# First tile of a fused vision-transformer block: another way for its rows into SBUF, and another moment for a clearing

**Profiler page.** The page is one execution under the profiler, slowest core; times in us unless marked ns, Lnnn a source line. Parts: engine busy times, 40 slices in busy tenths (PEclk is TensorE's granted clock), DMA queues, the critical chain, the costliest instruction groups (busy, mean ns, idle before and its releaser), DMA issues.

```text
span 1141.2 us, 21212 instructions
## 1 busy us (share of the span) xinstructions
PE 1047.2 (92%) x7392; PEld 560.1 (49%) x7392; DVE 841.5 (74%) x1608; ACT 513.2 (45%) x833; POOL 589.0 (52%) x517
## 2 busy tenths in 40 slices
PE   0786859999999999999999999999999994999998
PEld 0574334555555555554555555554545543455453
DVE  8997668687776868677776968677786837776765
ACT  5344474454546354454536354454546443222221
POOL 0554345474757456473756456474646543545441
PEclk9999788999999999999999999999999995999999
DMA  3577360433243242424233241433233076232211
GB/s 99 189 243 278 122 133 20 87 81 90 34 112 52 60 74 77 88 45 116 34 77 56 88 74 50 83 77 84 39 105 62 33 203 258 93 131 91 106 43 74
DMA packets 145436, 110.13 MB, mean 97 GB/s; under 512 B 112496, under 2 KB 131056, under 8 KB 145392
## 3 DMA queue, kind: packets, MB, share of 16 engines
q1 hardware_dynamic: 145392, 109.56, 35.5%
HBM read 51.85 MB, written 31.59 MB: 73 GB/s over the span
## 4 chain that ended last, share of the span: by engine, by line
PE 42%; DVE 24%; POOL 15%; issue 12%; ACT 4%; DMA 1%; SPq 1%; POOLq 0%; DVEq 0%; ACTq 0%
PE bank L451 23%; PE bank L644 13%; POOL s_work L1417 8%; PE bank L442 4%; POOL s_work L1426 4%; DVE s_work L1013 3%; DVE s_work L1168 3%; DVE s_weights L997 2%; POOL s_work L1421 2%; DVE s_work L1138 2%; ACT s_work L781 1%; ACT s_work L799 1%; DVE s_work L1145 1%; DVE s_work L1018 1%; PE bank L531 1%
## 5 line engine op out<-in xcount | busy, mean ns | idle before, releaser
L451 PE MATMUL bank<-s_weights,s_work 128*128 128x512 f16 x3072 | 693.9, 381 | 6.0 <-DVE s_work L1026 5.6
L451 PEld LDWEIGHTS bank<-s_weights,s_work 128*128 128x128 f16 x3072 | 294.1, 98 | 340.9 <-DVE s_work L1026 6.4
L1417 POOL TENSOR_TENSOR s_work<-s_work 128x512 f32<-128x512 f32 x240 | 310.0, 1292 | 100.2 <-ACT s_work L799 88.3
L799 ACT ACTIVATE s_work<-s_work 128x512 f32<-128x512 uint16 x256 | 178.5, 716 | 131.1 <-POOL s_work L1417 74.9
L644 PE MATMUL bank<-s_weights 128*128 128x512 f16 x672 | 147.5, 379 | 0.0
L774 ACT ACTIVATE s_work<-s_work 128x512 f32<-128x512 f32 x64 | 40.4, 631 | 163.7 <-POOL s_work L1421 163.7
L1057 DVE SCALAR_TENSOR_TENSOR s_work<-bank,s_work 64x512 f16<-64x512 f32 x64 | 44.1, 689 | 84.8 <-ACT s_work L745 84.3
L644 PEld LDWEIGHTS bank<-s_weights 128*128 128x128 f16 x672 | 65.7, 98 | 76.1
L1421 POOL TENSOR_TENSOR s_work<-s_work 128x512 f32<-128x512 f32 x64 | 66.7, 1042 | 67.8 <-DVE s_work L1141 67.8
L1168 DVE TENSOR_SCALAR s_work<-s_work 128x512 uint16<-128x512 uint16 x256 | 93.4, 424 | 0.0
L1404 POOL TENSOR_TENSOR s_work<-s_work,s_eps 128x1 f32<-128x1 f32 x16 | 6.0, 373 | 163.1 <-DVE s_work L1036 163.1
(11 more groups left out here) (115 smaller groups left out, 1191.4 us busy)
## 6 DMA issues: line engine op xcount, KB each, us to landing
s_work<-h_scratch SPq DMA_DIRECT2D x48, 512.0 KB, 4.1
s_work<-s_work SPq DMA_DIRECT2D x384, 64.0 KB, 2.2
s_work<-in_w_t SPq DMA_DIRECT2D x32, 512.0 KB, 4.8
h_scratch<-s_work SPq DMA_DIRECT2D x32, 512.0 KB, 2.8
out_h<-s_work SPq DMA_DIRECT2D x16, 512.0 KB, 2.6
wf_scratch<-s_work SPq DMA_DIRECT2D x7, 896.0 KB, 6.1
s_weights<-wf_scratch SPq DMA_DIRECT2D x7, 896.0 KB, 9.2
s_work<-in_c_t SPq DMA_DIRECT2D x16, 128.0 KB, 2.7
```

Source lines behind the costliest of these rows:

```text
L451: last = nc.tensor.matmul(bank[:, :], x[:, xp, k], w(k, wp, half), start=(k == 0 and n == 0), stop=(k == KT - 1 and n == 2))
L799: nc.scalar.activation(dq_term[:, v % 2] if v else dq_w, dq_mask[:, v % 4], ACT.Copy, scale=dq_lut[:, v:v + 1]).then_inc(S["dq_termed"], 1)
L1417: Gp.tensor_tensor(dq_w, dq_w, dq_term[:, v % 2], ALU.add).then_inc(S["dq_sum"], 1)
```

**Old kernel.**

| | us |
|---|---|
| time, median of 3 runs (lowest to highest) | 1141.06 (1140.56 to 1141.27) |
| profiled execution: its own time | 1142.98 |
| profiled execution: span in the trace | 1141.2 |
| TensorE busy (matmul) | 1047.2 (92%) |
| VectorE busy | 841.5 (74%) |
| ScalarE busy | 513.2 (45%) |
| GpSimd busy | 589.0 (52%) |

**Reference program.**

```python
def reference(x, A_abslog, A_phase, wq, wk, wv, wo, qweight, lut4, lut8, bias):
    h = tok(A_abslog, A_phase, x, 1024)                       # (32, 64, 1024)
    h = h + attn(layernorm(h), wq, wk, wv, wo)
    return h + ffn(layernorm(h), qweight, lut4, lut8, bias)

def tok(A_abslog, A_phase, C, L):                             # the mixer: 64 rows x 64 modes per image
    dtA = log(exp(A_abslog + 1j * A_phase))
    Cc = (C[..., 0] + 1j * C[..., 1]) * (exp(dtA) - 1.0) / dtA
    K = exp(dtA[:, :, None] * arange(L))
    return 2.0 * einsum('chn,hnl->chl', Cc, K).real

def attn(x, wq, wk, wv, wo, n_heads=32):                      # causal, rotary, 64 tokens per image
    ...
def ffn(x, qweight, lut4, lut8, bias):                        # weights from 4-bit codes and a table per row
    ...
```

**Modification.** SyncE's last four chunks are written out. For chunks 14 and 15, eight small DMAs each copy the first two images' rows from the SBUF stage straight into the tile `h_in` (4 KB each); the other 112 rows of the first tile come from the scratch in two DMAs, issued when the stores of the first 14 chunks have landed. The statistics of the first tile wait for all 18 of these. So that `h_in` may be written while the last chunks are mixed, the table that the mixing still reads (`table_x`) becomes a buffer of its own behind the rest of the table. The splits of weight pieces 18 and 19 move behind the first tile's statistics and behind its split, and GpSimd's clearing of `v_bd` waits for the first tile's norm.

```diff
@@ -49,8 +49,9 @@
 TWO_PI = 6.2831854820251465
 UNDER_TWO_PI = 6.283185005187988
 
-COLS = {"x1": (0, 16), "x2": (16, 16), "y1": (32, 16), "y2": (48, 16), "p1": (64, 4), "p2": (68, 4), "ar": (72, 1), "ai": (73, 1)}
-J = 74
+COLS = {"x1": (0, 16), "x2": (16, 16), "y1": (0, 16), "y2": (16, 16), "p1": (32, 4), "p2": (36, 4), "ar": (40, 1), "ai": (41, 1)}
+JX, JR = 32, 42
+DIRECT = 2
 
 XC, YC, PC, AC = slice(0, 16), slice(16, 32), slice(32, 36), slice(36, 37)
 JM = 37
@@ -136,7 +137,8 @@
 
         A = carver()
         w_stage = A(F32, STAGES, L)
-        table = A(F32, T, J)
+        table_rest = A(F32, T, JR)
+        table_x = A(F32, T, JX)
         abslog, phase = A(F32, T), A(F32, T)
         gr, gi, g_t1, g_t2, g_t3 = (A(F32, T) for _ in range(5))
         gp1, gp2, gp_t = (A(F32, T, L1) for _ in range(3))
@@ -147,7 +149,7 @@
         c_in = A(F32, STAGES, HC, 2, IMAGES)
 
         A2 = carver()
-        A2(F32, STAGES * L + T * J + 7 * T + 3 * T * L1 + JM)
+        A2(F32, STAGES * L + T * (JX + JR) + 7 * T + 3 * T * L1 + JM)
         turns, turns_abs, powers = (A2(F32, T, JM) for _ in range(3))
 
         B = carver()
@@ -209,7 +211,7 @@
         S = {n: sem(n) for n in (
             "const_loaded ab_loaded c_loaded_0 c_loaded_1 c_loaded_2 c_loaded_3 w_loaded_0 w_loaded_1 w_loaded_2 w_loaded_3 table_step turns_ready table_sin logs_ready powers_ready table_ready gp_ready "
             "q1_ready q2_ready w_mult wt_mult w_ready mixed h0_copied h0_stored_0 h0_stored_1 w_hi w_lo "
-            "h_loaded dq_masked dq_termed dq_sum ln_step var_ready rstd_ready xn_ready xt_pe xt_hi xt_lo "
+            "h_first h_loaded dq_masked dq_termed dq_sum ln_step var_ready rstd_ready xn_ready xt_pe xt_hi xt_lo "
             "q_pe q_scaled q_rotated qt_pe qt_hi qt_lo q_stacked k_pe k_scaled k_rotated kt_pe kt_hi kt_lo k_stacked "
             "v_pe v_hi_ready v_lo_ready s_pe s_masked s_max s_sub s_exp s_summed inv_ready s_normed pt_pe pt_hi pt_lo av_pe "
             "ot_hi ot_lo wo_pe h1_ready res_loaded h1_stored zeros_ready "
@@ -249,9 +251,9 @@
         def v_image(bank, i):
             return bank[i * T:i * T + T, :].rearrange("p (h d) -> p h d", d=HD)
 
-        def col(name):
+        def col(name, rows=slice(0, P), at=slice(0, T)):
             s, n = COLS[name]
-            return slice(s, s + n)
+            return (table_x if name[0] == "x" else table_rest)[rows, at, s:s + n]
 
 
         @block.sync
@@ -286,17 +288,44 @@
             for m in range(STAGES):
                 load_piece(m, m, True)
 
-            def four_chunks(g, last=False):
+            def four_chunks(g):
 
                 for k in range(STAGES):
                     n = STAGES * g + k
-                    if not last:
-                        load_c_chunk(n + STAGES, k)
+                    load_c_chunk(n + STAGES, k)
                     load_piece(n + STAGES, k)
                     mixer_store(n, k % 2)
             with sp.Fori(0, CHUNKS // STAGES - 1) as g:
                 four_chunks(g)
-            four_chunks(CHUNKS // STAGES - 1, last=True)
+
+            def early_rows(c):
+
+                rows = (CHUNKS - DIRECT) * HC
+                sp.dma_start(h_in[c * T:c * T + rows].rearrange("p (a l) -> p a l", a=L1), h0_rows[0][c * T:c * T + rows]).then_inc(S["h_first"], 16)
+
+            def direct_rows(n, par):
+
+                for c in range(IMGS):
+                    for q in range(L1):
+                        sp.dma_start(h_in[c * T + n * HC:c * T + n * HC + HC, q * L2:(q + 1) * L2],
+                                     h0_stage[q * IMAGES + c:q * IMAGES + c + 1, par]).then_inc(S["h_first"], 16)
+            n = CHUNKS - STAGES
+            load_piece(n + STAGES, 0)
+            mixer_store(n, 0)
+            load_piece(n + STAGES + 1, 1)
+            mixer_store(n + 1, 1)
+            sp.wait_ge(S["h0_copied"], 2 * (n + 2) + 2)
+            direct_rows(n + 2, 0)
+            mixer_store(n + 2, 0)
+            for par in range(2):
+                sp.wait_ge(S[f"h0_stored_{par}"], 16 * (CHUNKS - DIRECT) // 2)
+            early_rows(0)
+            early_rows(1)
+            load_piece(n + STAGES + 2, 2)
+            sp.wait_ge(S["h0_copied"], 2 * (n + 3) + 2)
+            direct_rows(n + 3, 1)
+            mixer_store(n + 3, 1)
+            load_piece(n + STAGES + 3, 3)
             for par in range(2):
                 sp.wait_ge(S[f"h0_stored_{par}"], 16 * CHUNKS // 2)
 
@@ -374,7 +403,6 @@
                 sp.wait_ge(S["av_pe"], NCH * TILES)
                 sp.dma_start(bias, a["bias_rows"]).then_inc(S["bias_loaded"], 16)
 
-            load_h(0)
             load_pieces(CHUNKS + STAGES, 3 * KT)
             load_words(0)
             load_lut(0)
@@ -670,13 +698,13 @@
             re, im, both = slice(0, N), slice(N, P), slice(0, P)
 
             def sine(name, rows, m, sign):
-                nc.scalar.activation(table[rows, :, col(name)], turns[rows, :, m], ACT.Sin,
+                nc.scalar.activation(col(name, rows), turns[rows, :, m], ACT.Sin,
                                      scale=sign * UNDER_TWO_PI).then_inc(S["table_sin"], 1)
 
             def cosine(name, rows, m, sign):
 
                 bias_at = half_pi[rows, 0:1] if sign > 0 else half_pi[rows, 1:2]
-                nc.scalar.activation(table[rows, :, col(name)], turns_abs[rows, :, m], ACT.Sin, bias=bias_at,
+                nc.scalar.activation(col(name, rows), turns_abs[rows, :, m], ACT.Sin, bias=bias_at,
                                      scale=-sign * UNDER_TWO_PI).then_inc(S["table_sin"], 1)
 
             act.wait_ge(S["turns_ready"], 1)
@@ -886,10 +914,11 @@
                 dq_hi()
 
             act.wait_ge(S["const_loaded"], 64)
-            for m in range(2 * KT + 1, 2 * KT + KT // 2):
+            for m in range(2 * KT + 1, 2 * KT + 3):
                 piece_hi(m // STAGES, m % STAGES)
             hi8(x_t, M[2], M[3], S["xt_pe"], S["xt_hi"], 0, XS)
-            pieces_hi(2 * KT + KT // 2, 3 * KT)
+            for m in range(2 * KT + 3, 3 * KT):
+                piece_hi(m // STAGES, m % STAGES)
             body(-1, False, True, False, 0, 0)
             hi8(x_t, M[2], M[3], S["xt_pe"], S["xt_hi"], 2, XS)
             pieces_hi(3 * KT + KT // 2, PIECES)
@@ -946,18 +975,18 @@
             st.link(V.tensor_tensor(g_t1, g_t1, g_t3, ALU.add))
             st.link(V.reciprocal(g_t1, g_t1))
 
-            def times_powers(first, n, m):
+            def times_powers(tab, first, n, m):
 
                 shape = [P, T, 2, n]
-                v = table[:, :, first:first + 2 * n].rearrange("p t (two n) -> p t two n", two=2)
+                v = tab[:, :, first:first + 2 * n].rearrange("p t (two n) -> p t two n", two=2)
                 V.tensor_tensor(v, v, powers[:, :, m].unsqueeze(2).broadcast_to(shape), ALU.mult).then_inc(S["table_ready"], 1)
 
             dve.wait_ge(S["powers_ready"], 1)
             dve.wait_ge(S["table_sin"], 8)
-            times_powers(COLS["ar"][0], 1, AC)
-            times_powers(COLS["p1"][0], L1, PC)
-
-            ar, ai = table[:, :, col("ar")], table[:, :, col("ai")]
+            times_powers(table_rest, COLS["ar"][0], 1, AC)
+            times_powers(table_rest, COLS["p1"][0], L1, PC)
+
+            ar, ai = col("ar"), col("ai")
             a3 = lambda x: x.unsqueeze(2)
             dve.wait_ge(S["table_ready"], 2)
             st.link(V.tensor_scalar(ar, ar, 1.0, None, ALU.subtract))
@@ -974,7 +1003,7 @@
             st.link(V.scalar_tensor_tensor(gi, gi, 2.0, g_t1, ALU.mult, ALU.mult))
 
             s4 = [P, T, L1]
-            p1, p2 = table[:, :, col("p1")], table[:, :, col("p2")]
+            p1, p2 = col("p1"), col("p2")
             gr4, gi4 = a3(gr).broadcast_to(s4), a3(gi).broadcast_to(s4)
             st.link(V.tensor_tensor(gp1, p1, gr4, ALU.mult))
             st.link(V.tensor_tensor(gp_t, p2, gi4, ALU.mult))
@@ -983,12 +1012,12 @@
             st.link(V.tensor_tensor(gp_t, p1, gi4, ALU.mult))
             V.tensor_tensor(gp2, gp2, gp_t, ALU.subtract).then_inc(S["gp_ready"], 1)
             dve.wait_ge(S["table_sin"], 9)
-            times_powers(COLS["x1"][0], L3, XC)
+            times_powers(table_x, COLS["x1"][0], L3, XC)
             dve.wait_ge(S["table_sin"], 13)
             for name in ("y1", "y2"):
                 for half in range(2):
                     hs = slice(half * T // 2, (half + 1) * T // 2)
-                    V.tensor_tensor(y_of(name, half), table[:, hs, col(name)], powers[:, hs, YC], ALU.mult).then_inc(S["table_ready"], 1)
+                    V.tensor_tensor(y_of(name, half), col(name, at=hs), powers[:, hs, YC], ALU.mult).then_inc(S["table_ready"], 1)
             dve.wait_ge(S["gp_ready"], 1)
             dve.wait_ge(S["table_ready"], 7)
 
@@ -1011,7 +1040,7 @@
                     half, ys = n // (CHUNKS // 2), slice(n * HC % (T // 2), n * HC % (T // 2) + HC)
                     for name, q, ready in (("1", q1_pow, "q1_ready"), ("2", q2_pow, "q2_ready")):
```

(12 more changed lines are left out.)

**Estimate beforehand.** No engine full; a serial hand-over from last mixing copy to first Q product bounds the span. Rows over a microsecond sooner and norm 3.1 us shorter give about 4 us, about 2 survive: 1141.06 - 2.0 = 1139.1 us, between 1137.0 and 1141.0.

**Outcome.** The kernel needs nearly the same time, 0.29% more.

| | kernel before | changed kernel |
|---|---|---|
| time, median of 13 runs each (lowest to highest), us | 1141.42 (1138.8 to 1142.78) | 1144.57 (1141.62 to 1145.72) |
| ratio to before, 95% interval | 1 | 1.0029 (1.002 to 1.0037) |
| profiled execution: its time, span, us | 1142.98, 1141.2 | 1145.24, 1143.5 |

The change made the kernel slower, by 0.29%, about 3.3 us (0.0029 x 1141.4).

The account below looks back on a forecast made before the run.

Parts of the forecast that it names:

- the arrival of the rows: First tile's rows, before its statistics: chunk 15's eight small transfers land near 110.2, over a microsecond sooner than before.
- near 108: SyncE's issue of the last of chunk 15's eight small transfers, at 0.34 to 0.53 us each, behind one more weight load.
- the store's place at 104.74: Moment the kernel before issued its last store; chunk 15's small transfers can't be issued before the copy that released it.
- The clearing: GpSimd's clearing beside the first tile's norm (3.97 us from 113.90): put behind the norm, it gives back about 3.1 us.
- The weight pieces: VectorE before dequantization: piece 23 needs piece 19's slot, requested near 118.5, finishes near 124 to 125, against 126.14 before.
- the 4 us that it expected to win: Earlier start of the x transposes and Q product, about 4 us, of which about 2 survive to the end.
- The other side: Sixteen small transfers queue behind store and weight loads, rows no earlier, piece 23 later: costs 2.5 us, 1143.6; slower 0.09.

**Why the prediction was wrong.**

The prediction said 1139.1 us, about 2 us faster; the kernel became 3.3 us slower, ratio 1.0029 (1.002 to 1.0037).

**Main cause.** SyncE's queue takes about 0.6 us to issue one of the sixteen small SBUF-to-SBUF DMAs, one after the other: 5.12 us for chunk 14's eight and 4.92 us for chunk 15's. Chunk 14's eight stand in front of everything else that the first tile needs, so chunk 15's began 4.45 us after the start of the copy that released them, and the first tile's statistics could start 3.36 us later, counted from the start of ScalarE's last mixing copy (104.12 in the kernel before, 103.53 in the changed one), than by way of the scratch. With chunk 15's eight alone, and chunk 14's rows brought with the others from the scratch, the statistics came 3.37 us earlier than in the changed kernel, and the time fell from 1144.57 us to 1141.1, level with the kernel before (ratio 1.0, 0.9991 to 1.0009).

**The step that failed: the arrival of the rows.** The prediction had the eight DMAs of chunk 15 go out right after their copy and one weight load, the last near 108, and the rows arrive near 110.2, which is 6.1 us after the copy of the kernel before. In the changed kernel the last was issued at 112.33 and the statistics started at 114.16, 10.63 us after the copy. Two terms were wrong.

- The queue was not free. Chunk 14's eight come first in the program, and that chunk's store and the two DMAs of early rows (the 112 that come from the scratch) stand behind them; the prediction counted none of these. Chunk 15's eight began 4.45 us after the start of the copy, where the prediction's terms (the store's place at 104.74 and a weight load) give about 1.15.
- The issue of one was priced at 0.34 to 0.53 us, by a store and by weight loads that start or end in HBM, and "near 108" is the lower end of that. It took 0.57 to 0.79, and the eight 4.92 us. The nearer price stood in the trace of the kernel before: its own SBUF-to-SBUF DMAs, 64 KB each, which stack q and k, took 0.61 us to issue (median):

```profile
L314 SPq DMA_DIRECT2D s_work<-s_work x384: 585/611/2819, 143.8 to 936.0; - x192
```

**The clearing was judged right.** The prediction gave 3.1 us for the norm without the clearing beside it. The norm went from 3.97 us to 0.81, and with this line alone in the kernel before the time is 1139.02 us, ratio 0.9978 (0.9968 to 0.9988), 2.5 us faster. So the direct rows with what they moved cost the changed kernel about 5.8 us (3.3 + 2.5) and hid a good change. By the two runs that undo one part each, about 3.5 of these are the late rows (chunk 15's eight alone) and 2.2 the late weight pieces (requested and split one place earlier). The Trainium skill, page "SBUF — State Buffer", section "Who interferes with whom", says that a VectorE operation in a two-port mode, which tensor_scalar can enter, and a GpSimd instruction exclude each other, and the later one waits for the end of the earlier. The trace agrees: the norm that started 0.09 us after the 3.51 us clearing ended at 117.87, 0.55 us after the clearing's end, where with nothing on GpSimd beside it the whole takes 0.81. In which mode it ran the trace does not say.

**The weight pieces were seen, and priced too low.** The prediction let them take 2 of the 4 us that it expected to win. It knew that piece 23 would wait for piece 19's slot, and put its request near 118.5 (14.4 us after the copy) and its end at 124 to 125. The request came at 123.25 (19.7 after the copy), the piece landed in 3.84 us and was done at 129.44. Most of that delay is not the pieces' own: the rows were 4.55 us later than predicted, and the piece followed them. But where the rows came as early as before, with chunk 15's eight alone, the moved pieces still started dequantization 3.14 us later than in the kernel that moves only the clearing (22.02 against 18.88 us after the copy), and so took back what the clearing had won. Of these, 0.87 us is a term that the prediction did not have: GpSimd's one-column add, slower beside the split of piece 18. With pieces 18 and 19 loaded and split one place earlier, and all small DMAs kept, dequantization started 2.5 us earlier than in the changed kernel and the time was 1142.17 us, 2.2 us of the loss.

**The other side.** It named small transfers queueing behind the store and the weight loads, rows no earlier than before and a late piece 23, at 1143.6 us, and gave slower only 0.09. The time was near that, but mostly by another mechanism. A store (0.35 us to issue) and one weight load (0.48) did stand in front of chunk 15's eight; the queue was held far longer by the small ones themselves, 10.04 us for the sixteen, and the large ones stood behind chunk 14's. When ScalarE's queue issued chunk 15's eight instead, small transfers did come late beside large ones: the statistics started 12.20 us after the copy beside 512 KB transfers, and 8.86 without them, so the time didn't improve (1144.62 us).

**What stays open.** The move of the table was not tried alone; the mixing in the traces shows no cost of it. Chunk 15's eight alone together with the weight pieces in their old places was not tried either, so whether the direct way can win anything is not shown.

**What to carry to other kernels.**

A short cut past HBM made of many small DMAs is paid for at the issuing queue: count all that stand in the queue ahead of the last one needed, at the issue time of the same kind of DMA in the same trace, and compare that with the one store and one load that it replaces (here, from the copy to the statistics, 7.26 us with eight small ones against 7.27). What is queued behind them (here weight loads) comes later too, and what it releases turns into a new wait. When a change has several parts, run the cheap one alone: here one line gave a gain that the other parts took back and more.

**What the runs showed of the hardware that was not expected.**

- Issue time does not go by size: a 4 KB DMA from SBUF to SBUF held SyncE's queue for 0.57 us or more, a 64 KB one for 0.61 (median), and in the changed kernel a 512 KB store to HBM for 0.35 to 0.44 us.
- A second issuing queue shared out the issue time and nothing else: with ScalarE's queue the last small DMA was out 6.30 us after the copy instead of 9.37, but beside 512 KB transfers from SyncE the statistics started 3.34 us later than without. The Trainium skill, page "DMA: Bandwidth & Descriptors", section "Rules for kernel authors", says that spreading DMAs over issuing engines saves issue time but adds no bandwidth, since all run on the same 16 DMA engines. These two runs agree as far as they go: issue time was saved, and the rows came no sooner; what bandwidth they had was not measured.
- GpSimd's one-column add took 1.06 us beside VectorE's split of a weight piece and 0.19 otherwise: 0.87 us of the 3.16 that the norm gave back went to what was put beside the hand-over.
- The mixing falls into two rhythms. On the chain of waits of the kernel before a chunk takes 5.67 us (53.95 to 59.62), with VectorE's add at 1.41 us; at the same place in the execution with eight small DMAs the next one takes 4.07 (53.65 to 57.72), with the add at 0.60. The kernel before has three of the long steps there and the other one, which is most of the 3.65 us between the ends of their mixing. What sets the rhythm stays open.
